# Third key operand's constants as two filled rows, small columns by head in the load

### What does this kernel compute?

```python
x = x + cross_attention0(layernorm(x), ctx)     # 256 queries, 512 keys, key mask
x = x + encoder_layer(layernorm(x))             # self attention, 256 keys; then 8 experts, top 2, relu
x = x + cross_attention1(layernorm(x), ctx)     # 512 keys, mask per query and key
x = x + experts(layernorm(x))                   # 8 experts, top 1, gelu

# cross_attention0: queries and keys are normalised within each head
q = _ln((x @ Wq.T + bq).reshape(b, s1, h, d), qn_w, qn_b) * scale
k = _ln(k, kn_w, kn_b)
p = softmax(where(mask, einsum('bihd,bjhd->bhij', q, k), -inf))
out = einsum('bhij,bjhd->bihd', p, v).reshape(b, s1, c) @ Wo.T + bo
```

### What was edited?

The add over the whole of `Kop[2]` goes; two fills write the pattern of two bf16 values of -1 into its rows 32 and 96, behind the zero fill. The small columns come in one new pack, `by_head`, whose load reads the rows in the order of the heads, so `heads_first`, its products and the copies behind them go. GpSimd's split of the third attention's keys waits for the parts of the first attention's queries. The load of `by_head` stands between those of `keys` and `first`; no warm products are added.

```diff
+TWO_OF_MINUS_ONE = struct.unpack("f", struct.pack("I", 0xBF80BF80))[0]
...
-    ("first", (("gmat", H), ("lnw", 4), ("wv0", D))),
+    ("by_head", (("gmat", H), ("lnw", 4), ("bk2", 1), ("bk1", 1), ("bq1", 1), ("bq2", 1))),
+    ("first", (("wv0", D),)),
...
+                if group == "by_head":
+                    src = src.rearrange("(d h) c -> h d c", h=H)
...
             load("keys")
+            load("by_head")
             load("first")
...
-            sp.wait_ge(k2_blank, 2)
+            sp.wait_ge(k2_blank, 3)
...
             G.memset(Kop[2][:].bitcast(F32), 0.0).then_inc(k2_blank, 1)
             pool.wait_ge(k2_blank, 1)
-            pool.wait_ge(dve_const, 4)
-            G.tensor_scalar(Kop[2][:], Kop[2][:], special[0][:], None, ALU.add).then_inc(k2_blank, 1)
+            for j in range(2):
+                row = HALF * j + ROW_MAX
+                G.memset(Kop[2][row:row + 1, :, :].bitcast(F32), TWO_OF_MINUS_ONE).then_inc(k2_blank, 1)
+            pool.wait_ge(k2_blank, 3)
...
             a = A[2]
+            pool.wait_ge(A[0].parts_ready[1], 1)
             pool.wait_ge(k2_full, 1)
...
-            act.wait_ge(small_ready, 1)
+            act.wait_ge(loaded["by_head"], 16)
...
-            act.wait_ge(biases_ps, 1)
-            S.copy(bias_columns[:, 0:3], PS[:, 3, 32:35]).then_inc(biases_ready, 1)
             act.wait_ge(A[2].proj_ps[0], 1)
-            act.wait_ge(biases_ready, 1)
-            S.activation(kfull2[:], PS[:, 6, :], ACT.Identity, bias=bias["bk2"]).then_inc(k2_full, 1)
+            S.activation(kfull2[:], PS[:, 6, :], ACT.Identity, bias=pack["bk2"]).then_inc(k2_full, 1)
...
-            pe.wait_ge(loaded["first"], 16)
-            pe.wait_ge(orders_ready, 2)
-            pe.wait_ge(folded_ready[1], 1)
-            small_columns()
-            pe.wait_ge(small_ready, 1)
+            pe.wait_ge(loaded["by_head"], 16)
             head_variances(0, SK)
             pe.wait_ge(turned, 1)
             project_centred(1, xT, SQ)
+            pe.wait_ge(loaded["first"], 16)
             value_products(0, ctxT, 2)
...
             pe.wait_ge(loaded["middle"], 16)
-            bias_column(("bk2", "bk1", "bq1"))
 
             project(2, 0, ctxT, SK, 6)
             turn_deviations(1, SQ)
-            pe.wait_ge(loaded["last"], 16)
-            pe.wait_ge(biases_ready, 1)
-            bias_column(("bq2",))
             keep_warm(WARM_HEADS)
```

More of the change, by code:

```diff
@@ L3 @@
 from contextlib import ExitStack
+import struct
 F32 = mybir.dt.float32
@@ L50 @@
     ("keys", (("ctxT", SK),)),
-    ("first", (("gmat", H), ("lnw", 4), ("wv0", D))),
+    ("by_head", (("gmat", H), ("lnw", 4), ("bk2", 1), ("bk1", 1), ("bq1", 1), ("bq2", 1))),
+    ("first", (("wv0", D),)),
     ("first_rows", (("bv0", D), ("bv2", D))),
-    ("middle", (("wk2", D), ("bk2", 1), ("wv2", D), ("wo0", D), ("wk1", D), ("bk1", 1), ("wq1", D), ("bq1", 1), ("wv1", D),
+    ("middle", (("wk2", D), ("wv2", D), ("wo0", D), ("wk1", D), ("wq1", D), ("wv1", D),
                 ("wo1", D))),
@@ L56 @@
                      ("affine3", D), ("gateB0", E), ("gateB1", E))),
-    ("last", (("wq2", D), ("bq2", 1), ("wo2", D), ("affcol", 2), ("gateW0", E), ("gateW1", E))),
+    ("last", (("wq2", D), ("wo2", D), ("affcol", 2), ("gateW0", E), ("gateW1", E))),
 )
@@ L212, in build @@
         wT = sb("wT", [E, P])
-        pack, packs = {}, {}
+        pack = {}
         for group, names in PACKS:
             tile = sb(f"pack_{group}", [P, sum(w for _, w in names)])
-            packs[group] = tile
             pack[group] = tile
@@ L224, in build @@
         ctxT, ident, cmat = pack["ctxT"], pack["ident"], pack["cmat"]
-        heads_first, cmat_first = sb("heads_first", [P, P]), sb("cmat_first", [P, D])
+        cmat_first = sb("cmat_first", [P, D])
         weights_first = {f"w{n}": sb(f"w{n}_first", [P, D]) for n in ("k2", "k1", "q1", "q2")}
[L227 to L231, removed]
+        gmat, lnw = pack["gmat"], pack["lnw"]
         b2s = sb("b2s", [E, 2, D])
@@ L254, in build @@
         warm_ready, eps_ready = sem("warm_ready"), sem("eps_ready")
-        small_ps, small_ready, biases_ps, biases_ready = sem("small_ps"), sem("small_ready"), sem("biases_ps"), sem("biases_ready")
-        orders_ready, weights_ready = sem("orders_ready"), sem("weights_ready")
+        cmat_ready, weights_ready = sem("cmat_ready"), sem("weights_ready")
         fold_ps, folded_ready = [sem("head_k_fold_ps"), sem("head_q_fold_ps")], [sem("head_k_folded"), sem("head_q_folded")]
@@ L512, in high_part @@
                 S.activation(parts[i][kq][:, 0, :], PS[:, kq, 0:w], ACT.Identity,
-                             bias=bias[f"b{'kq'[kq]}{i}"]).then_inc(a.hi_ready[kq], 1)
+                             bias=pack[f"b{'kq'[kq]}{i}"]).then_inc(a.hi_ready[kq], 1)
             def middle_part(i, kq):
@@ L596, in _ @@
             centre(1, SQ)
-            act.wait_ge(small_ready, 1)
+            act.wait_ge(loaded["by_head"], 16)
             high_part_normed(0)
             repeat_deviations(1, SQ // P)
-            act.wait_ge(biases_ps, 1)
-            S.copy(bias_columns[:, 0:3], PS[:, 3, 32:35]).then_inc(biases_ready, 1)
             act.wait_ge(A[2].proj_ps[0], 1)
-            act.wait_ge(biases_ready, 1)
-            S.activation(kfull2[:], PS[:, 6, :], ACT.Identity, bias=bias["bk2"]).then_inc(k2_full, 1)
+            S.activation(kfull2[:], PS[:, 6, :], ACT.Identity, bias=pack["bk2"]).then_inc(k2_full, 1)
             middle_part(0, 0)
             high_part_normed(1)
-            act.wait_ge(biases_ps, 2)
-            S.copy(bias_columns[:, 3:4], PS[:, 3, 35:36]).then_inc(biases_ready, 1)
             S.activation(unused[:], eps[:, 0:1], ACT.Exp)
@@ L699, in rest_part @@
                 w = (a.keys, a.nq)[kq]
-                V.scalar_tensor_tensor(rest[kq][:, 0:w], PS[:, kq, 0:w], bias[f"b{'kq'[kq]}{i}"], parts[i][kq][:, 0, :],
+                V.scalar_tensor_tensor(rest[kq][:, 0:w], PS[:, kq, 0:w], pack[f"b{'kq'[kq]}{i}"], parts[i][kq][:, 0, :],
                                        ALU.add, ALU.subtract).then_inc(a.rest_ready[kq], 1)
@@ L841, in _ @@
             dve.wait_ge(loaded["fold"], 16)
-            V.tensor_copy(cmat_first[:].rearrange("p (h d) -> p h d", d=DH), by_head(cmat)).then_inc(orders_ready, 1)
-            V.tensor_copy(heads_first[:].rearrange("p (h d) -> p h d", d=DH), by_head(ident)).then_inc(orders_ready, 1)
+            V.tensor_copy(cmat_first[:].rearrange("p (h d) -> p h d", d=DH), by_head(cmat)).then_inc(cmat_ready, 1)
             dve.wait_ge(x_loaded, 16)
@@ L849, in _ @@
                 V.tensor_scalar(shift[:, t:t + 1], mv[:, t, 0:1], rs[:, t:t + 1], -1.0, ALU.mult, ALU.mult).then_inc(rs_ready, 1)
-            dve.wait_ge(small_ps, 1)
-            V.tensor_copy(small[:], PS[:, 3, 0:H + 4]).then_inc(small_ready, 1)
             over_deviation(0)
-            dve.wait_ge(small_ready, 1)
+            dve.wait_ge(loaded["by_head"], 16)
             dve.wait_ge(loaded["first_rows"], 16)
@@ L873, in _ @@
             norm(N[1], X, XN)
-            dve.wait_ge(biases_ready, 1)
             rest_part(1, 0)
@@ L897, in _ @@
             norm(N[4], X, XN)
-            dve.wait_ge(biases_ready, 2)
             rest_part(2, 1)
@@ L941, in fold @@
                 mm(PS[:, 2 + kq, D:D + 1], cmat_first[:], pack[b], start=True, stop=True).then_inc(fold_ps[kq], 1)
[L943 to L952, removed]
             def project_centred(kq, src, w):
@@ L1033, in turn_step @@
                         pe.wait_ge(a.v_ready, a.nk)
-                        pe.wait_ge(biases_ready, 2)
                 if what == "rows":
@@ L1233, in _ @@
             pe.wait_ge(loaded["fold"], 16)
-            pe.wait_ge(orders_ready, 1)
+            pe.wait_ge(cmat_ready, 1)
             fold(0)
```

### What did one profiled run look like?

One profiled execution on the slowest core, in us unless ns is written; L12 is line 12 of the kernel. 1 busy time (PEld: TensorE's weight loads), 2 busy tenths in 40 slices (PEclk: granted clock), 3 DMA queues, 4 the chain that ended last, 5 costly groups with the idle time before them and its releaser, 6 DMA issues.

```text
span 155.0 us, 2995 instructions; the slowest of 8 cores (148.6 to 155.0 us)
## 1 busy us (share of the span) xinstructions
PE 128.4 (83%) x1150; PEld 74.7 (48%) x1150; DVE 83.9 (54%) x215; ACT 75.0 (48%) x180; POOL 36.8 (24%) x67
## 2 busy tenths in 40 slices
PE   7799960577969887997887998998677899999993
PEld 2579720132323332443544544993332445469993
DVE  2303489946596898224476435855388941442132
ACT  4433470056676788710555830740415656139750
POOL 8984999996000000001000001002000000010000
PEclk9999995555555899999965599999999999999999
DMA  4789920003599981000000000000000000000000
GB/s 134 134 217 269 271 89 0 0 2 138 102 151 280 388 293 51 4 0 0 0 4 0 4 0 0 0 4 0 0 2 0 4 0 4 0 0 6 0 0 17
DMA packets 7182, 9.95 MB, mean 64 GB/s; under 512 B 504, under 2 KB 4480, under 8 KB 7168
## 3 DMA queue, kind: packets, MB, share of 16 engines
q1 hardware_dynamic: 7168, 9.76, 23.6%
HBM read 9.30 MB, written 0.46 MB: 63 GB/s over the span
## 4 chain that ended last, share of the span: by engine, by line
PE 49%; issue 20%; DVE 18%; ACT 6%; DMA 3%; POOL 2%; SPq 1%; POOLq 0%; DVEq 0%; ACTq 0%
PE PS L1206 7%; PE PS L998 7%; PE PS L1215 6%; DVE kparts L707 6%; PE PS L1099 5%; PE PS L1049 5%; DVE mst L736 5%; PE PS L1074 4%; DMA pack_keys<-in_keys 3%; ACT prob L539 2%; PE PS L956 2%; PE PS L935 2%; PE PS L923 2%; PE PS L961 2%; ACT Qop L525 2%
## 5 line engine op out<-in xcount | busy, mean ns | idle before, releaser
L539 ACT ACTIVATE prob<-PS 128x512 f32<-128x512 f32 x56 | 30.6, 595 | 16.0 <-PE PS L1074 15.5
L935 PE MATMUL PS<-warm 128*128 128x512 bf16 x93 | 26.1, 407 | 1.2 <-POOL warm L412 0.9
L394 POOL TENSOR_TENSOR rs<-veps,minus_half 128x1 f32<-128x1 f32 (+1 forms) x5 | 2.9, 578 | 95.6 <-DVE veps L662 95.6
L736 DVE TENSOR_REDUCE mst<-PS 128x2 bf16<-128x1024 f32 x16 | 19.1, 1227 | 7.2 <-PE PS L1049 7.2
L1049 PE MATMUL PS<-Kop,Qop 64*128 64x512 bf16 (+1 forms) x64 | 13.0, 454 | 5.9 <-ACT Qop L525 1.5
L1099 PE MATMUL PS<-prob,Vop 128*9 128x128 f32 (+1 forms) x320 | 16.8, 342 | 0.1
L1074 PE MATMUL PS<-Qop,Kop 64*128 64x128 bf16 (+1 forms) x160 | 13.2, 277 | 1.8 <-ACT prob L539 1.7
L935 PEld LDWEIGHTS PS<-warm 128*128 128x128 bf16 x93 | 9.9, 109 | 9.9 <-issue 2.8
L525 ACT ACTIVATE Kop<-PS,special_k 128x512 bf16<-128x512 f32 x11 | 7.0, 685 | 14.5 <-PE PS L1002 12.1
L577 ACT ACTIVATE hid<-PS,w1s 128x128 f32<-128x128 f32 x48 | 12.9, 376 | 0.5 <-PE PS L1206 0.4
L998 PE MATMUL PS<-kparts,select_k 32*128 32x512 bf16 (+1 forms) x48 | 6.6, 472 | 7.8 <-DVE kparts L707 7.7
(11 more groups left out here) (183 smaller groups left out, 173.2 us busy)
## 6 DMA issues: line engine op xcount, KB each, us to landing
w1s<-in_w SPq DMA_DIRECT2D x1, 2064.0 KB, 13.1
w2s<-in_w SPq DMA_DIRECT2D x1, 2048.0 KB, 18.5
w1s<-in_w SPq DMA_DIRECT2D x1, 1032.0 KB, 10.1
w2s<-in_w SPq DMA_DIRECT2D x1, 1024.0 KB, 13.0
Kop<-kept_k SPq DMA_DIRECT2D x12, 64.0 KB
pack_middle_rows<-in_middle_rows SPq DMA_DIRECT2D x1, 520.0 KB, 9.1
pack_middle<-in_middle SPq DMA_DIRECT2D x1, 449.5 KB, 7.7
kept_k<-kparts SPq DMA_DIRECT2D x1, 384.0 KB, 2.6
```

The lines of the kernel that those rows point to most:

```text
L539: S.activation(prob[:, u % 2, (2 * k + s % 2) * BANK:(2 * k + s % 2 + 1) * BANK], PS[:, score_place(s), :], ACT.Exp, scale=a.exp_scale).th ...
L736: V.tensor_reduce(mst[:, g, b, ROW_MAX:P:HALF], PS[:, at:at + 2, :], AX.X, ALU.max).then_inc(a.turn_done, 1)
L935: mm(PS[:, bank, :], repeated(P), repeated(BANK), start=True, stop=True)
```

### What were the times without the change?

| | us |
|---|---|
| time, median of 3 runs (lowest to highest) | 156.06 (155.1 to 156.78) |
| the profiled execution's own time | 156.82 |
| its span on the slowest core (all cores) | 155.0 (148.6 to 155.0) |
| TensorE products busy | 128.4 (83%) |
| VectorE busy | 83.9 (54%) |
| ScalarE busy | 75.0 (48%) |
| GpSimd busy | 36.8 (24%) |

### What was predicted before the run?

The operands of the first attention were taken to set the end at the change's place. From 156.06 us, 8.6 us of wait and 1.0 us of clock were subtracted, giving 146.5 us, range 143.3 to 149.5.

### Faster or slower?

The kernel now needs 6.7% less time.

The changed kernel takes 145.59 us (144.69 to 146.21) where the kernel before, on the same chip, takes 156.01 us: a ratio of 0.933, interval 0.926 to 0.940. The profiled execution took 146.21 us; its span is 144.4 us on the slowest core, now core 7, and 137.7 to 144.4 us over all. VectorE is busy for 75.7 us instead of 83.9, GpSimd for 30.0 instead of 36.8, TensorE's products for 120.8 instead of 128.4. From here on a time is the median of all runs, while a ratio compares only runs in which neither die of the chip was slowed.

A forecast was written before the change was run, and what follows sets the result against it.

The forecast's parts named there:

- The main cause: Operands of the first attention: GpSimd's 10.63 us add over the third key operand holds VectorE's keys' low part for 8.46 us.
- the first term: Start of the keys' operand on TensorE: moves from 29.03 to about 20.4 us once the add goes, 8.6 us gained.
- The step on the columns: Ahead of the keys' projection: without six bias products (1.26 us) the low part starts near 19.3, not 20.43; new load counted nothing.
- The step on the fills: GpSimd's two one-row fills, 1.80 us each, end near 23 us and leave VectorE alone; keys' low part takes 0.75 us.
- The clock: Building of the operands: begins at full clock with the wait gone, falls a few us in; some 1 us gained.

### Why was the forecast right, and where it was not?

The forecast was 146.5 us, between 143.3 and 149.5; the changed kernel took 145.59 us, and the kernel before 156.01 us.

**The main cause was named rightly.** The forecast read the 8.46 us of one VectorE subtraction as a hold by GpSimd's 10.63 us add over the third key operand. Putting the add back in place of the two row fills and keeping all else gave 156.75 us against 156.71 us before; the fills without the loading of the columns by head gave 146.18 us. Keeping the add but starting it after the queries' parts gave 143.00 us. So the gain does not come from a shorter GpSimd queue, but from the add no longer running beside the making of the parts.

The Trainium skill, "SBUF — State Buffer", section "Who interferes with whom", says that a VectorE instruction with two inputs from SBUF (the memory in which the engines' operands lie) contends with a GpSimd instruction that reads SBUF and not with one that only writes it. A cast, by the same section of the Trainium skill, can enter a mode that takes the port pair shared with GpSimd, and then whichever of the two issues first keeps the pair for its whole instruction while the other is blocked. The traces agree in which operations are held: the subtraction took 8.45 us beside the add and 0.69 us beside a fill, and the cast was held by both (10.60 us beside the add, up to 1.84 us beside a fill, 0.29 us alone).

**The size of the first term, 8.6 us, came out, but partly by luck.** The forecast took it from the start of the keys' operand on the slowest core, which was to move from 29.03 to 20.4 us. On the slowest core it moved to 20.93 us, by 8.1 us. On average over the cores that start moved only from 20.5 to 18.0 us, as on six cores the keys were done before the add held anything. What moved on every core is the start of the queries' operand products, by 8.65 us on average. The forecast saw one core, on which the keys were late and their low part was held; on five cores the queries' low part was held, for 9.09 us instead of 0.43 us, and on one the cast, for 10.61 us. Whichever operation without an input from PSUM comes first after the add begins pays until about its end.

**The step on the columns is not borne out.** It took the six bias products, 1.26 us on the chain, out, let the low part of the keys start 1.1 us earlier, and counted nothing for the new load. The mean start over the cores is 17.07 us before and 17.02 us after. The new load was not free: the load of the pack of middle weights is issued at 4.8 us instead of 4.0 us, where 0.4 us of delay was expected, and it lands at 12.6 instead of 12.0 us on average. GpSimd has to wait for it on seven cores instead of three. On the slowest core after the change it waited 3.35 us, and the projection began at 15.50 us. How much of the 1.1 us this took is not shown. The fills alone came within 0.3 us of the full change by the ratios, with intervals too wide to call the columns worth nothing.

**The step on the fills failed.** The forecast took it that the fills leave VectorE alone. They hold the cast: 0.64 to 1.84 us where it takes 0.29 us with all three fills moved behind the queries' parts. With the fills there the kernel took 143.13 us, 2.5 us less; about 0.9 us of those 2.5 are this hold, the rest is not settled. The hold is not new: before the change the zero fill stretched the cast to between 1.11 and 1.85 us on five cores.

Neither error shows in the sum, because the forecast let the seven products without use, which keep TensorE busy there, hold it to 20.4 us whatever VectorE did, and on the slowest core after it is these products that the operand follows, at 20.93 us. That the two times are so close is luck: on that core TensorE had waited 3.90 us for the middle weights, and at a granted clock of 0.50 the seven products took 2.95 us, where they took 1.69 us on a core at 1.00.

**The clock came out as expected in kind, and the term roughly in size.** A fall a few us into the building was expected, and 1 us gained: on the slowest core the granted clock is 1.00 from 22 to 24 us and 0.54 from 24 to 26 us, and the mean gain behind the start of the queries' products is 1.26 us. The twelve products with which that stretch begins took 1.46 us on all eight cores before, and 0.82 or 0.83 us on six cores after; on the other two, with a granted clock of 0.50 and 0.55 from 18 to 20 us, they took 1.33 and 1.46 us. That all of the 1.26 us is the clock was not shown, and the same stretch became another 1.6 us shorter when the fills were moved.

### What carries over to other kernels?

A VectorE operation that takes many times its usual length beside a long GpSimd operation may be held by it, as three kinds of operation were here (9.09 us instead of 0.43, 9.12 instead of 0.48, 10.61 instead of 0.29); before making the GpSimd work cheaper, try moving it behind the operations it holds, since here the unchanged 10.63 us add, placed later, gave 143.0 us (0.907 of the time before), the fills in the old place 145.6 us (0.933), and the fills placed later 143.1 us (0.914). Look at every core before naming the operation that pays: the cores differ in which one meets the long operation. VectorE's maxima (1.23 us) and additions (0.41 us) with an input from PSUM kept their lengths beside the add, so a stretch of them was a good place for it here.

### What had not been expected of the hardware

A fill of a single partition took as long as one of all 128 (1.84 and 1.80 us) and held the cast as well.

A subtraction was let go before the add's recorded end (28.88 against 30.07 us on core 0 before, 26.43 against 27.88 us on core 4), while a cast was held to the end itself (29.76 against 29.61 us on core 7). GpSimd's recorded spans are rough, but on every core, before and with the add put back, a held operation with two tensors from SBUF ends 1.2 to 1.5 us before the add's recorded end, and a held cast 0.1 to 0.2 us behind it.

The early products run at two speeds among the cores of one execution. In the kernel before, the projection of the keys, from the timelines of core 0 and then of core 5:

```profile
6.82 2.07 PE L956 MATMUL PS<-pack_keys,folded_k 128*128 128x512 f32 x2 [1.00 <-DMA pack_keys<-in_keys]
```

```profile
6.00 1.12 PE L956 MATMUL PS<-pack_keys,folded_k 128*128 128x512 f32 x2 [0.93 <-DMA pack_keys<-in_keys]
```

The granted clock reads 1.00 from 5 to 9 us on both. On all eight cores the seven products without use that begin at 0.88 us took 3.17 us, where seven such products took 1.69 us on core 5 at 14.98 us. Three of the eight cores show the longer time in each of the two kernels' profiled executions, not the same ones (0, 1, 7 before; 2, 4, 6 after). On those cores the low part of the keys starts later: at 19.5 us on average and not 15.6 before, at 18.1 and not 16.4 after. That is more than the column term, and no run here shows what decides it.
